# Conv, scan and last stage reordered, running sums split earlier, experts' down rows stacked

**Profiler page.** One profiled execution on the slowest core, in us unless ns is written; L12 is line 12 of the kernel. 1 busy time (PEld: TensorE's weight loads), 2 busy tenths in 40 slices (PEclk: granted clock), 3 DMA queues, 4 the chain that ended last, 5 costly groups with the idle time before them and its releaser, 6 DMA issues.

```text
span 646.3 us, 9714 instructions
## 1 busy us (share of the span) xinstructions
PE 551.0 (85%) x3109; PEld 451.5 (70%) x3110; DVE 428.4 (66%) x911; ACT 302.2 (47%) x645; POOL 177.6 (27%) x171
## 2 busy tenths in 40 slices
PE   1941775799999999889889769999988989999997
PEld 1840455688878787668677536777767757989897
DVE  5989988644343356497985939888886885455331
ACT  2572341354444442468777844554546535152320
POOL 0157212433232053151400158667610000000000
PEclk9985786999798999789899969999989999999999
DMA  8200700233232251120100000000050000000101
GB/s 298 107 23 32 189 1 17 82 110 96 76 109 73 66 181 41 33 65 10 58 0 2 1 10 3 3 2 2 2 197 1 1 0 1 18 16 2 33 1 65
DMA packets 24260, 32.73 MB, mean 51 GB/s; under 512 B 4912, under 2 KB 19728, under 8 KB 24224
## 3 DMA queue, kind: packets, MB, share of 16 engines
q1 hardware_dynamic: 15200, 17.84, 8.7%
q0 software_dynamic: 3408, 9.31, 5.1%
q10 hardware_dynamic: 5616, 5.11, 2.3%
HBM read 22.85 MB, written 9.40 MB: 50 GB/s over the span
## 4 chain that ended last, share of the span: by engine, by line
PE 62%; DVE 25%; ACT 6%; issue 5%; DMA 1%; SPq 1%; ACTq 0%; DVEq 0%
PE bank L399 16%; PE bank L401 14%; PE bank L400 14%; PE bank L550 4%; DVE cv L829 3%; DVE xhat L1538 2%; PE bank L1962 2%; PE bank L560 2%; PE bank L1848 2%; DVE xs L829 2%; DVE stats L1515 2%; PE bank L565 2%; PE bank L1977 1%; DVE X L806 1%; PE bank L541 1%
## 5 line engine op out<-in xcount | busy, mean ns | idle before, releaser
L1305 POOL DMA_INDIRECT gx<-normed_rows,row_i x39 | 38.8, 994 | 87.0 <-PE bank L1962 61.1
L1848 PE MATMUL bank<-K,xhat 128*128 128x128 f32 x128 | 25.1, 329 | 42.7 <-DVE xhat L1538 42.7
L1313 POOL DMA_INDIRECT xs<-slots_out,slot_i x32 | 35.8, 1119 | 70.9 <-DVE X L806 41.1
L399 PE MATMUL bank<-xTh,w1h 128*128 128x512 f32 x128 | 52.7, 412 | 0.8 <-DVE xTl L1560 0.8
L1848 PEld LDWEIGHTS bank<-K,xhat 128*128 128x128 f32 x128 | 17.5, 160 | 49.5 <-issue 40.1
L400 PE MATMUL bank<-xTl,w1h 128*128 128x512 f32 x128 | 50.1, 392 | 0.0
L401 PE MATMUL bank<-xTh,w1l 128*128 128x512 f32 x128 | 50.1, 391 | 0.0
L1120 DVE TENSOR_TENSOR stage<-stage,bank 128x512 f32<-128x512 f32 x32 | 22.0, 687 | 40.9 <-ACT stage L1077 40.7
L1077 ACT ACTIVATE stage<-bank 128x512 f32<-128x512 f32 x32 | 19.1, 598 | 63.0 <-PE bank L401 62.9
L829 DVE SCALAR_TENSOR_TENSOR cv<-xin,cw,cv 128x512 f32<-128x512 f32 x51 | 37.7, 744 | 8.6 <-ACT cv L613 8.4
L550 PEld LDWEIGHTS bank<-xdt,Mt 128*128 128x128 f32 x256 | 33.5, 205 | 7.3 <-issue 5.2
(11 more groups left out here) (307 smaller groups left out, 1797.4 us busy)
## 6 DMA issues: line engine op xcount, KB each, us to landing
slots_out<-yo ACTq DMA_DIRECT2D x39, 128.0 KB, 1.7
gul<-in_w_gu_t SPq DMA_DIRECT2D x4, 704.0 KB, 9.1
X<-in_x SPq DMA_DIRECT2D x4, 512.0 KB, 6.9
normed_rows<-xhat SPq DMA_DIRECT2D x4, 512.0 KB, 3.7
w_raw<-in_w_t SPq DMA_DIRECT2D x4, 512.0 KB, 5.7
out<-X SPq DMA_DIRECT2D x4, 512.0 KB, 2.9
stage<-in_w_in SPq DMA_DIRECT2D x2, 644.0 KB, 5.1
d1l<-in_w_down_t SPq DMA_DIRECT2D x2, 512.0 KB, 5.8
```

What stands on the lines that cost most here:

```text
L399: nc.tensor.matmul(o, ah, bh, start=first, stop=False)
L1305: g.indirect_dma_start(gx[j % 4][:], None, xn_dram, bass.IndirectOffsetOnAxis(row_i[:, j:j + 1], 0)).then_inc(s_gx[j % 4], 16)
L1313: g.indirect_dma_start(got[t % 4][:, k, :], None, ys_dram, bass.IndirectOffsetOnAxis(slot_i[:, k, t:t + 1], 0)).then_inc(s_got[t % 4], 16)
L1848: last = nc.tensor.transpose(norm_bank(n, k)[:, i * P:(i + 1) * P], xhat[:, c * TPC + i, k * P:(k + 1) * P], ident)
```

**Starting point.**

- median of 3 runs: 649.34 us (648.82 to 650.04)
- the profiled execution's own time: 648.12 us
- its span in the trace: 646.3 us
- TensorE busy: 551.0 us, 85%
- VectorE busy: 428.4 us, 66%
- ScalarE busy: 302.2 us, 47%
- GpSimd busy: 177.6 us, 27%
- mean granted TensorE clock: 0.923 of full
- chain that ended last: 62% TensorE, 25% VectorE, 6% ScalarE, 5% issue

**Reference program.**

```python
x = x + attn(layernorm(x))
# experts: 8 of width 176, two per row, and a shared one of width 352
x = x + sum_e(cw[:, e] * ((silu(x @ wg[e].T) * (x @ wu[e].T)) @ w_down[e].T)) + shared(x)
# state-space block, chunks of a scan with running sums
z, xbc, dt = split(x @ W_in)                   # 512, 768, 8 columns
xbc = silu(causal_conv1d(xbc, conv_w, conv_b)) # 4 taps
dt = softplus(dt + dt_bias); dA = dt * A
y = ssd_chunked(x, dt, A, B, C, D)             # uses cumsum(dA), exp(segsum(dA))
x = x + rmsnorm(y * silu(z), norm_w) @ W_out
# MLP
hidden = fwht(silu(x @ W1.T) * (x @ W3.T))     # fast Walsh-Hadamard over 1024
x = x + hidden @ W2.T
```

**Patch.**

- Experts: the 48 rows of the down weights' high part are stored twice, at partitions 0 and 64, with the 16 between them filled with zeros from 32 on by GpSimd; the gated hidden rows of that part are written twice likewise, and the second copy becomes the low part. One product then gives high by high and low by high, and a second one high by low. VectorE has one more operation in `gated` and one more in `hidden_low`, the loads of that part are two each and wait for the fill.
- Last shared units: the square root, the scaling and the splitting of the next norm stand earlier among the units.
- Conv: dt has bank 0 to itself, and TensorE waits for its reader ahead of the next norm's transposes and no longer ahead of the second z rows.
- Last chunk of conv: three steps of softplus per tap in place of two, the running sums' products ahead of the third z rows, their first piece evicted after the second z, their split ahead of the last unit's taps; the exponentials come after the last x rows.
- Scan: four steps unrolled at the end in place of two; variance, scaling of the first four rows' tiles and their statistics are spread over these steps.
- Last stage: the first butterfly comes at unit 4 in place of unit 7, and the others at 7 and 8 in place of 8 and 9.

```diff
--- before.py
+++ after.py
@@ -44,6 +44,9 @@
 HT = HID // P
 
 IDENT, TRI, AFTER, BEFORE, HADAMARD = range(5)
+
+
+STACK = 64
 
 
 def build_program(nc, x, consts, wq, bq, wkv, bkv, gate_t, w_gu_t, w_down_t, sw_gu_t, sw_down_t, w_in, conv_w,
@@ -325,16 +328,22 @@
         parts = [slice(e, e + half) for e in range(0, E, half)]
         placed = [(guh[:, k, es, :], gul[:, k, es, :], w_gu_t[k * P:(k + 1) * P, es, :]) for k in range(KT) for es in parts]
         placed += [(d1h[:, es, :], d1l[:, es, :], w_down_t[es, 0:P, :].rearrange("e f d -> f e d")) for es in parts]
-        placed += [(d2h[0:F2, es, :], d2l[0:F2, es, :], w_down_t[es, P:F, :].rearrange("e f d -> f e d")) for es in parts]
+        placed += [(d2h[0:STACK + F2, es, :], d2l[0:STACK + F2, es, :], w_down_t[es, P:F, :].rearrange("e f d -> f e d")) for es in parts]
+        pieces_of = lambda i: 2 if i >= 6 else 1
         LOADS_B = LOADS_A
 
         def place(eng, i):
             _, low, dram = placed[i]
-            eng.dma_start(low.bitcast(F32), dram).then_inc(s_pld[i], 16)
+            if pieces_of(i) == 1:
+                eng.dma_start(low.bitcast(F32), dram).then_inc(s_pld[i], 16)
+                return
+            eng.wait_ge(s_set, 9)
+            for lo in (0, STACK):
+                eng.dma_start(low[lo:lo + F2].bitcast(F32), dram).then_inc(s_pld[i], 16)
 
         def placed_high(act, i):
             high, low, _ = placed[i]
-            act.wait_ge(s_pld[i], 16)
+            act.wait_ge(s_pld[i], 16 * pieces_of(i))
             nc.scalar.activation(high, low.bitcast(F32), ACT.Copy).then_inc(s_phi, 1)
 
         def placed_low(dve, i):
@@ -418,11 +427,11 @@
         reused = lambda n: n - 1 if n == LAST_UNIT else n - 2
         SEQ_CHUNKS = NC // NB
         TAPS = CONV - 1
-        dt_bank = lambda c: banks[4 + 5 * c % 2]
-        z_bank = lambda c, i: banks[4 + (5 * c + 1 + i) % 2]
+        dt_bank = lambda c: banks[0]
+        z_bank = lambda c, i: banks[4 + i % 2]
         back_bank = lambda c, i: banks[2 + (5 * c + i) % 2]
         SCAN_PEEL = 3 * NB
-        SCAN_TAIL = NT - NB
+        SCAN_TAIL = NT - 2 * NB
         carries = lambda j: not isinstance(j, int) or j < NT - NB
         CUM_HIGH, CUM_REST, CUM_MIDDLE, CUM_LOW = 2, 3, 4, 5
         CUM_STORED = CUM_LOW + 16 * PIECES
@@ -446,16 +455,12 @@
                 return last
 
             def dt_rows(c):
-                need(pe, s_zs, TPC * c - 1)
                 for i in range(TPC):
                     last = rows_of(c, i, dt_bank(c)[:, i * NH:(i + 1) * NH], slice(D_IN - NH, D_IN))
                 last.then_inc(s_dt, 1)
 
             def z_rows(c, i):
-                if i == 1:
-                    pe.wait_ge(s_dtb, c + 1)
-                else:
-                    need(pe, s_zs, TPC * c + i - 1)
+                need(pe, s_zs, TPC * c + i - 1)
                 rows_of(c, i, z_bank(c, i)[:], slice(0, DI)).then_inc(s_z, 1)
 
             def b_back(c):
@@ -501,13 +506,14 @@
                 z_rows(c, 1)
                 xbc(c, 5)
                 if c + 1 < NC:
+                    pe.wait_ge(s_dtb, c + 1)
                     pe_norm(pe, 2 * NC + c + 1)
-                z_rows(c, 2)
                 if c == NC - 1:
                     pe.wait_ge(s_dA, 1)
                     for i, weights in enumerate((tri, after, ones[:])):
                         mm(banks[0][:, i * P:(i + 1) * P], weights, dts[:, 2].rearrange("p t h -> p (t h)"), start=True, stop=True)
                     mm(banks[1][:, 0:P], dts[:, 2].rearrange("p t h -> p (t h)"), tri, start=True, stop=True).then_inc(s_cum, 1)
+                z_rows(c, 2)
                 x_back(c, 0)
                 z_rows(c, 3)
                 x_back(c, 1)
@@ -668,6 +674,9 @@
                 if c == NC - 1:
                     raw(c, 5)
                 z_silu(c, 1)
+                if c == NC - 1:
+                    act.wait_ge(s_cum, 1)
+                    a(cum_pieces[:, 0], banks[1][:, 0:P], ACT.Copy).then_inc(s_cum, 1)
                 if c + 1 < NC:
                     norm_high(act, 2 * NC + c + 1)
                 z_silu(c, 2)
@@ -675,18 +684,16 @@
                 silu(c, 4)
                 z_silu(c, 3)
                 x_rows(c, 1)
-            act.wait_ge(s_cum, 1)
-            a(cum_pieces[:, 0], banks[1][:, 0:P], ACT.Copy).then_inc(s_cum, 1)
             silu(NC - 1, CONV_TILES - 1)
-            a(ex3[:].rearrange("p i t h -> p (i t h)"), banks[0][:, 0:3 * P], ACT.Exp).then_inc(s_ex3, 1)
             x_rows(NC - 1, 2)
             x_rows(NC - 1, 3)
+            a(ex3[:].rearrange("p i t h -> p (i t h)"), banks[0][:, 0:3 * P], ACT.Exp).then_inc(s_ex3, 1)
             b_rows(NC - 1)
             act.wait_ge(s_Bt, NC)
             act.wait_ge(s_xTl, KT * 3 * NC)
             act.wait_ge(s_z, NT)
             scan_loop(act, ((0, act_copies), (3, act_yT), (4, act_project), (0, act_segments), (3, act_square)),
-                      {NT - 1: rms_first_sqrt, NT: mlp_first_sqrt, NT + 2: mlp_first_high})
+                      {NT - 4: rms_first_sqrt, NT: mlp_first_sqrt, NT + 2: mlp_first_high})
 
         def w1_quarter(q):
             return (slice(None), slice(None), slice(None), slice(q * HID // 4, (q + 1) * HID // 4))
@@ -857,6 +864,14 @@
                 dve.wait_ge(s_dt, c + 1)
                 v.tensor_tensor(dts[:, 0, c * TPC:(c + 1) * TPC, :], dt_bank(c)[:, 0:TPC * NH].rearrange("p (t h) -> p t h", h=NH),
                                 bc(head_row[:, 2, :].rearrange("p (o h) -> p o h", o=1), [P, TPC, NH]), ALU.add).then_inc(s_dtb, 1)
+
+            def cum_split():
+                dve.wait_ge(s_cum, CUM_HIGH)
+                v.tensor_tensor(cum_rest, banks[1][:, 0:P], cum_pieces[:, 0], ALU.subtract).then_inc(s_cum, 1)
+                dve.wait_ge(s_cum, CUM_REST)
+                v.tensor_copy(cum_pieces[:, 1], cum_rest).then_inc(s_cum, 1)
+                dve.wait_ge(s_cum, CUM_MIDDLE)
+                v.tensor_tensor(cum_pieces[:, 2], cum_rest, cum_pieces[:, 1], ALU.subtract).then_inc(s_cum, 1)
 
             def softplus(i):
 
@@ -908,20 +923,16 @@
                         if c + q == 0 and k == TAPS - 1:
                             split_low(dve, v, W_OUT)
                         if c == NC - 1 and q:
-                            for i in range(2):
-                                softplus(2 * (TAPS * (q - 1) + k) + i + 3)
+                            for i in range(3):
+                                softplus(3 * (TAPS * (q - 1) + k) + i + 3)
+                        if c == NC - 1 and q == 4 and k == TAPS - 1:
+                            cum_split()
                     if c < NC - 1 and q == 2:
                         dt_biased(c)
                 if c + 1 < NC:
                     halo_rows(c + 1, 0)
                     dve_rest(dve, 2 * NC + c + 1)
 
-            dve.wait_ge(s_cum, CUM_HIGH)
-            v.tensor_tensor(cum_rest, banks[1][:, 0:P], cum_pieces[:, 0], ALU.subtract).then_inc(s_cum, 1)
-            dve.wait_ge(s_cum, CUM_REST)
-            v.tensor_copy(cum_pieces[:, 1], cum_rest).then_inc(s_cum, 1)
-            dve.wait_ge(s_cum, CUM_MIDDLE)
-            v.tensor_tensor(cum_pieces[:, 2], cum_rest, cum_pieces[:, 1], ALU.subtract).then_inc(s_cum, 1)
             dve.wait_ge(s_ex3, 1)
             v.tensor_tensor(w, dt, ex3[:, 1], ALU.mult).then_inc(s_wst, 1)
             dve.wait_ge(s_xtr, NT)
@@ -930,23 +941,33 @@
             for b in range(NB):
                 v.memset(S[b][:], 0.0).then_inc(s_S, 1)
             scan_loop(dve, ((1, dve_mix), (2, dve_sums), (3, dve_yT), (2, dve_skip), (2, dve_gate)),
-                      {NT - 1: mlp_first_rows, NT: mlp_first_moments, NT + 1: mlp_first_scale, NT + 2: mlp_first_low})
+                      {NT - 4: mlp_first_var, NT - 3: mlp_first_out, NT - 2: mlp_first_out2, NT - 1: mlp_first_stats, NT: mlp_first_moments, NT + 1: mlp_first_scale, NT + 2: mlp_first_low})
 
         FIRST_DONE = NB * (TPC - 1) + 1
 
-        def mlp_first_rows(dve):
-            v = nc.vector
+        def mlp_first_var(dve):
             dve.wait_ge(s_sq, FIRST_DONE)
-            v.tensor_scalar(rms[:, 0, 0:TPC], ssq[:, 0:TPC], 1.0 / DI, EPS, ALU.mult, ALU.add).then_inc(s_rms, 1)
+            nc.vector.tensor_scalar(rms[:, 0, 0:TPC], ssq[:, 0:TPC], 1.0 / DI, EPS, ALU.mult, ALU.add).then_inc(s_rms, 1)
+
+        def mlp_first_out(dve):
             dve.wait_ge(s_rmss, 1)
-            v.reciprocal(rms[:, 2, 0:TPC], rms[:, 1, 0:TPC]).then_inc(s_rms, 1)
+            nc.vector.reciprocal(rms[:, 2, 0:TPC], rms[:, 1, 0:TPC]).then_inc(s_rms, 1)
             dve.wait_ge(s_rms, 2)
             dve.wait_ge(s_po, FIRST_DONE)
-            mamba_out(0)
+            mamba_out(0, 0, 2)
+
+        def mlp_first_out2(dve):
+            mamba_out(0, 2, TPC)
+
+        def mlp_first_stats(dve):
+            dve.wait_ge(s_x3, TPC)
+            for i in range(TPC):
+                norm_stats(3 * NC, i)
 
         def mlp_first_moments(dve):
-            dve.wait_ge(s_x3, TPC)
```

(46 more changed lines are left out.)

**Outcome.** Faster: a run takes 1.2% less time than it did.

| | before | changed |
|---|---|---|
| median, 4 runs each on one chip | 649.69 us (648.82 to 651.62) | 642.40 us (639.79 to 643.67) |
| profiled execution, time and span | 648.12, 646.3 us | 643.10, 641.3 us |

The ratio of the mean times is 0.9879, with a 95% interval of 0.9839 to 0.9918: 7.3 us faster by the medians (5.3 to 10.5 us by the interval, as 0.0082 and 0.0161 of 649.69), where 15.6 us were forecast. The forecast range ended at 640.5 us at its slow end, so the time lies outside it.

A forecast was written before the change was run, and what follows sets the result against it. TensorE was taken as the limit in the experts' loop, the other parts acting where it idles; 4.6 + 1.5 + 2 + 0.5 + 4.5 + 2.5 = 15.6 us takes 649.3 to about 634 us, range 629.5 to 640.5 us.

The forecast's parts named there:

- One product fewer per slot tile: Experts' loop: two products replace three in the 48-row part, 0.12 us for each of 39 slot tiles, 4.6 us gained.
- The next norm's scaling ahead of the last unit of the shared experts: End of shared experts: in-projection waits 2.03 us for normalised transposes; earlier square root and scaling give back 1.5 us.
- One butterfly earlier: Last stage: the transform waits 3.1 us for the third butterfly; one butterfly earlier gives 2.5 us.
- Statistics spread over the scan's last steps: End of scan: TensorE's 3.04 us wait and 3.65 us of lower-clock products shrink, 4.5 us gained; weights' arrival holds the rest.
- Running sums split earlier: End of conv: split starts about 3 us earlier, but ScalarE's exponential and B rows then end last; 2 us gained.
- A free bank for dt: Conv stage: the freed bank of dt gives perhaps 0.5 us.
- The slower way out that the forecast named: Inner scan step: two 1.28 us table loads delay exponentials, TensorE's clock falls, expert steps stretch 0.3 us; 652 us, slower 0.04.

The follow-up runs named there:

- the stacking alone: The kernel before with only the twice-stored down rows of the experts and what belongs to them; 649.84 us, ratio 0.9974.

**Why the prediction was right in direction and wrong in size.**

The change saves 7.3 us where 15.6 us were forecast. **The main cause of the gain** is TensorE work and one wait taken off the path. Each of the 39 slot tiles has one product of 256 columns fewer, and the median step from one slot tile to the next went from 2.46 to 2.35 us: the stretch from the first gather to the first combination went from 141.25 to 136.59 us, and to 136.04 us with the stacking alone. And the wait for the third butterfly is gone: 2.9 us, shown by putting the butterfly back, which took the stretch from the last stage's start to its first transform from 33.25 to 36.13 us. **The main cause of the shortfall** is the end of the scan, where nothing was gained and 4.5 us were forecast: ScalarE met the load of the last stage's weights W1 before it had landed, and TensorE stood idle for 5.42 us behind it.

- *One product fewer per slot tile, 4.6 us: right.* Measured 4.7 us, and 3.6 to 5.2 us over all kernels with the stacking. The steady step gives 4.3 us of it (39 times 0.11), the same in all seven; what lies above that goes with the clock, which was 0.94 in the one trace of the old form and 0.96 to 0.97 in the others. The added VectorE operations cost nothing there, as said: with its 0.20 and 0.29 us operations in it the step is shorter by nearly one product.
- *The next norm's scaling ahead of the last unit of the shared experts, 1.5 us: right.* The stretch from the first combination to the first in-projection is 15.09 to 15.10 us in all six kernels that have it, and 16.44 and 16.46 us without: 1.35 us.
- *One butterfly earlier, 2.5 us: right,* with 2.9 us. The 3.1 us that the forecast read is the wait of TensorE's weight load; its products waited 2.7 us.
- *Statistics spread over the scan's last steps, 4.5 us: the step that failed.* The forecast set the rest of that time down to the weights' arrival, which it took as unchanged and as no limit on its 4.5 us. The work itself did become shorter: the stretch to the last tile's products fell from 79.06 to 76.74 us in every kernel with the new order, and where the W1 loads took 5.5 us at the median (in the run that put back one wait of TensorE in the conv stage) the scan from its fourth tile to the last stage took 89.49 us against 93.81 before, 4.3 us less. But the loads are issued once GpSimd has done its last tile, at 473.80 us before and 473.99 us after, and in the changed kernel they landed after 7.5 us in place of 5.7 (medians of the four). ScalarE's split of W1 stands in its program ahead of the eviction of a scan tile, and ScalarE takes its work in order. So it waited 3.06 us for the load and split for 2.0 us while TensorE idled 5.42 us; behind that wait TensorE ran 4 us at a granted clock of 0.50, which cost about 1.6 us more (the 5.4 us that later splits took from this place, less the 3.8 us by which the wait shrank). Before, ScalarE came to the split only at 483.71 us, behind VectorE's statistics, and the load had landed. The earlier statistics took away one wait and laid the next one bare. With the splits one scan step later the same stretch took 88.77 us, 5.4 us less than in the changed kernel, and the whole kernel 637.75 us.
- *Running sums split earlier, 2 us: mis-sized.* The stores to memory began 19.28 us after the start of the last conv chunk, against 22.46 us, so 3.2 us earlier. But the first exponential came only 0.5 us earlier in that measure (28.97 against 29.49 us, and 30.00 us in a second trace of the old order): the first segment product now waits for ScalarE's B rows, as the forecast said, and these, put behind the exponential's table load, end later than it allowed. 0.5 to 1.0 us.
- *A free bank for dt, 0.5 us: not shown, and the moved wait may cost time.* The change moved TensorE's wait for dt's reader. In the conv stage TensorE waits 8.8 us for the norm's rows in place of 4.3 us for dt's reader and 1.6 us for the norm, but the conv chunks took 84.5 and 86.7 us in the old order and 83.3 to 86.3 us in the new one. My explanation that the longer idle piece puts the critical work at the lower clock fell: with the wait put back they took 83.1 and 83.8 us, within the same spread. Yet with the wait back alone the kernel took 637.69 us. In all four kernels that have this wait the W1 loads took 5.4 to 5.7 us, in all four that lack it 6.8 to 7.5 us, so the slow loads may be a price of this very edit; that is not shown.
- *What the forecast left out:* the zeros of the stacked rows. GpSimd's fill of 1.83 us runs beside four VectorE operations ahead of the router, and these take 4.95 in place of 3.40 us: 1.6 us lost. Written by ScalarE in a gap of its own, the fill costs VectorE nothing (3.40 us). Nor is that all that was lost there: ScalarE, in order, stands for an expert weight load a few us later, 0.70 us before and 0.79 to 2.22 us with the stacking, so the first gather came between 0.5 and 4.3 us later after the four operations than before. The Trainium skill, page "SBUF — State Buffer", section "SBUF: two separate sides", states that GpSimd and, for some of its instructions, VectorE use one shared pair of ports under an exclusive lock, held for a whole instruction. The trace agrees: the fill runs from 67.50 to 69.34 us, and the VectorE operation beside it takes 1.97 us and ends at 69.49 us, where it takes 0.40 us when ScalarE writes the same bytes at another time.

The sum by the stretches: 4.7 + 1.35 + 2.9 + 0.7 for the running sums, less 1.6 for the fill and 0 at the end of the scan, is 8.05 us, beside 7.3 us measured and an interval of 5.3 to 10.5 us. All stretches of the two profiled executions add up to 5.0 us. What the sum leaves out is in the main not shown to be the change's: the conv chunks and the scan's first tiles were 1.9 us longer each, and the part behind the first transform 1.8 us shorter; with the stacking alone, whose instructions there are the old ones, they were 2.2 and 1.9 us longer and 1.6 us shorter. The slower way out that the forecast named, table loads at an inner scan step, did not happen: the table load of 1.28 us added there makes one exponential start 1.02 us behind the tile's first product in place of 0.20 us, VectorE needed its result only later, and the steady steps of the scan kept their 6.47 us.

What stays open is why the loads of W1 took longer. In all four kernels with a landing of 6.8 us or more, an instruction fetch of 0.02 MB on the queue q8 begins within 0.2 us of the first load's issue, and SyncE's issue of the second load takes 1.02 to 1.25 us in place of 0.46 to 0.47 us. Of the other four, the fetch comes in one at the load's end (the kernel before) and in three 8.3 us ahead of the load. Two of these three are the kernels with TensorE's wait in the conv stage put back. So when the fetch falls goes with the program that is run and not with the execution, as far as eight single traces can tell. In the changed kernel the rate also falls in mid load, and in the one with the wait put back it does not. These are windows of one microsecond in the middle of the load, the changed kernel first (window, length, busy us of TensorE, its weight loads, VectorE, ScalarE and GpSimd, granted clock, DMA share, GB/s):

```profile
477.00:478.00 1.00, 1.00 (x10) 1.00 (x11) 0.96 (x3) 0.98 (x3) 0.00 (x0) 1.00 0.98 182
478.00:479.00 1.00, 1.00 (x9) 0.95 (x9) 0.97 (x6) 0.53 (x1) 0.00 (x0) 1.00 0.84 217
479.00:480.00 1.00, 1.00 (x7) 0.52 (x5) 0.35 (x2) 0.20 (x1) 0.00 (x0) 1.00 0.74 180
```

```profile
476.00:477.00 1.00, 1.00 (x11) 1.00 (x11) 0.96 (x3) 1.00 (x1) 0.00 (x0) 1.00 1.05 408
477.00:478.00 1.00, 1.00 (x7) 0.74 (x7) 0.79 (x6) 0.33 (x2) 0.00 (x0) 1.00 0.92 295
478.00:479.00 1.00, 1.00 (x9) 0.73 (x7) 0.53 (x1) 1.00 (x3) 0.00 (x0) 1.00 0.98 344
```

The DMA engines are 0.98 busy at 182 GB/s and 1.05 at 408, so the single transfers take longer. That the fetch is what makes them slow was not tried, and it is over long before the load's middle; the two come together in these eight traces, and no more than that is shown.

**What to carry to other kernels.**

When a wait is taken away in a stage where in-order engines also serve the next stage's loads, ask which load each engine will now meet earlier than it lands: a split that never waited before can hold up a tile's eviction behind it. Put such a split behind the last work that others wait for, and count a stage's gain only up to that load. A fill, however small, goes to an engine and a moment that hold up nobody.

**What the runs showed of the hardware that I had not expected.**

- The clock behind one and the same wait differs between executions: behind 2.7 us of idle time ahead of the first transform it was 0.68 in the trace of the kernel before and 1.00 in that with the stacking alone, whose instructions there are the same, 5.35 against 3.80 us for 15 products. The 16 products of the scan's first tile took 2.72 us in the trace of the kernel before and 3.51 us in all seven others, the one with the same instructions there included. A difference of 2 us between two traces is thus no proof of a cause. The Trainium skill, page "TensorE: Matmul & The Clock Gate", section "What's actually happening", states that the clock is passed at half or full rate according to how busy the engine has recently been; the traces agree that both rates occur (0.43 and 0.23 us from one product of 512 columns to the next behind that wait), and show that equal waits did not end at equal rates.
- The same four loads of 512 KB took 5.4 to 5.7 us to land in four kernels and 6.8 to 7.5 us in four others, and among the four kernels whose scan ends with the same instructions the one with a wait of TensorE put back in the conv stage, over 100 us earlier, took 5.5 and three 6.8, 7.3 and 7.5 us.
